# Layer 1's keys and values projected during the routing, and expert rows scattered to their tokens and loaded per batch

## The edit

- Layer 1's values are projected in the tail of attention 0 and behind it, its keys between the router's transposes and logits. The bias of the values is no longer added to them; it is turned through the output projection and added to that bias. The context is loaded into buffers of the second expert's weights, which are loaded once the projections are done.
- The index list now also gives each expert row its token and its rank (first or second expert). GpSimd scatters each chunk's result to that row of DRAM, four chunks behind the gathers. After the last chunk eight plain loads bring the rows back, batch by batch.
- VectorE combines batches 0 and 1 (batch 1 after the queries of batch 0), GpSimd batches 2 and 3; the statistics and reciprocal roots follow per batch, later ones without ScalarE.
- The transposes of the last block's quantised weights run between the down products of the last chunk.
- In the last block, rounding goes through int8 on GpSimd (first block of x on VectorE) and, for the product, on VectorE and ScalarE; gate, up and transposes have more buffers, the loops are unrolled, the greatest value is reduced in two parts, and GpSimd adds the residual.
- The sigmoid of the clip factors is built from Exp, and its use and that of the gates moves behind the opening of attention 0.

```diff
...
     xn_v = xn_dram.rearrange("(b t p) d -> b p t d", p=P, t=TB)
-    eo_v = eo_dram.rearrange("(c r p) d -> c p r d", p=P, r=CH // P)
+    eo_v = eo_dram.rearrange("(k b t p) d -> b k p t d", k=2, t=TB, p=P)
...
@@ -459,32 +467,41 @@
...
+            def later_values(b):
+                sp.wait_ge(s("a_v1"), 2 * (b + 1))
+                sp.dma_start(v_dram[1, b], v_two[b % 2]).then_inc(s(f"v1_put{b % 2}"), 16)
+
+            def later_keys(b):
+                sp.wait_ge(s("d_kv"), 2 * (b + 1))
+                for m in range(KD):
+                    sp.dma_start(k_dram[1, b, m, 1:3].rearrange("c p n -> p c n"), k_two[b % 2][:, m, :, :].bitcast(F32)).then_inc(s(f"kv_put{b % 2}"), 16)
+                    sp.dma_start(k_dram[1, b, m, 0], k_two[b % 2][:, m, 0, :].bitcast(F32)).then_inc(s(f"kv_put{b % 2}"), 16)
+
...
@@ -536,7 +553,14 @@
                         stack(L, b + 1, 2)
 
             attention(0)
-            sp.wait_ge(s("d_misc"), DVE_MISCS[0, END[-1]])
+            sp.wait_ge(s("pe_pv"), weighed_by(0, NB - 2, NU - 1, TB - 1))
+            for m in range(KD):
+                sp.wait_ge(s(f"q_put{m}"), q_put_done(0, NB - 1))
+            context_in(0)
+            context_in(1)
+            sp.wait_ge(s("pe_pv"), weighed_by(0, NB - 1, NU - 1, TB - 1))
...
@@ -546,8 +570,13 @@
 
             weights(0, 0)
             for b in range(NB):
+                later_values(b)
+            for b in range(NB):
                 sp.wait_ge(s("d_xna"), TB * (b + 1))
                 sp.dma_start(xn_v[b], xn_all[:, TB * b:TB * (b + 1), :]).then_inc(s("xn_put"), 16)
+            for b in range(NB):
+                later_keys(b)
+            sp.wait_ge(s("pe_kv"), 4 * NB)
...
             for b in range(NB):
...
+                    if L and b == 1:
+                        combine(2)
+                        combine(3)
+
+                def combine(b):
+                    g.wait_ge(s(f"taken{b}"), 32)
+                    rows, done = x_res[:, TB * b:TB * (b + 1), :], 4 * (b - 2)
+                    share = cT_b.rearrange("p k n -> p (k n)").rearrange("p (t d) -> p t d", d=D)
+                    for k in range(2):
+                        nc.gpsimd.tensor_tensor(share, gbuf[b][:, k], wts[:, k, TB * b:TB * (b + 1)].unsqueeze(2).broadcast_to([P, TB, D]), ALU.mult).then_inc(s("p_cmb"), 1)
+                        g.wait_ge(s("p_cmb"), done + 2 * k + 1)
+                        nc.gpsimd.tensor_tensor(rows, rows, share, ALU.add).then_inc(s("p_cmb"), 1)
+                        g.wait_ge(s("p_cmb"), done + 2 * k + 2)
 
...
@@ -641,8 +688,17 @@
                 g.wait_ge(s("p_wq"), n + 1)
 
 
+            def scatter(c):
+
+                g.wait_ge(s("d_eo"), c + 2)
+                for r in range(NR):
+                    j = c * NR + r
+                    nc.gpsimd.indirect_dma_start(out=eo_dram, out_offset=bass.IndirectOffsetOnAxis(ap=dest_i[:, j:j + 1], axis=0),
+                                                 in_=eo_sb[c % 2][:, r, :], in_offset=None).then_inc(s(f"eo_put{c % 2}"), 16)
+
             g.wait_ge(s("xn_put"), 16 * NB)
-            g.wait_ge(s("d_rev"), 1)
+            g.wait_ge(s("v1_put1"), 16 * NB // 2)
+            g.wait_ge(s("d_rev"), 2)
             for c in range(NE):
                 if c >= 2:
                     g.wait_ge(s("pe_xt"), c - 1)
@@ -652,42 +708,62 @@
                                                  in_offset=bass.IndirectOffsetOnAxis(ap=rev_i[:, j:j + 1], axis=0)).then_inc(s(f"xp_in{c % 2}"), 16)
                 if 1 <= c < 4:
                     quantise(c - 1)
-            for i in range(2):
-                g.wait_ge(s(f"eo_put{i}"), 16 * NE // 2)
-
-            for i in range(NT):
-                if i >= 8:
-                    g.wait_ge(s("d_cmb"), i - 7)
-                for k in range(2):
-                    nc.gpsimd.indirect_dma_start(out=gbuf[:, 2 * (i % 8) + k, :], out_offset=None, in_=eo_dram,
-                                                 in_offset=bass.IndirectOffsetOnAxis(ap=pos_i[:, k, i:i + 1], axis=0)).then_inc(s(f"taken{i % 8}"), 16)
+                if c >= 4:
+                    scatter(c - 4)
+            for c in range(NE - 4, NE):
+                scatter(c)
...
+            def later_value(n):
+
+                b, half = n // 2, n % 2
+                if n == 0:
+                    pe.wait_ge(s("later_in"), 16 * 7)
+                if half == 0:
+                    pe.wait_ge(s(f"ctx2_in{b}"), 16)
+                if n >= 4:
+                    pe.wait_ge(s("a_v1"), n - 3)
+                for j in range(2):
+                    tile = 2 * half + j
+                    for k in range(KD):
+                        ins = nc.tensor.matmul(ps[:, n % 4, j * D:(j + 1) * D], cT_four[b][:, k, tile * P:(tile + 1) * P], wvT[1][:, k, :],
+                                               start=k == 0, stop=k == KD - 1)
+                ins.then_inc(s("pe_kv"), 1)
+
+            def later_key(n):
+
+                b, m = n // 2, n % 2
+                if n >= 2:
+                    pe.wait_ge(s("d_kv"), n - 1)
+                for k in range(KD):
+                    ins = nc.tensor.matmul(ps[:, 6 + m, :], wkT[1][:, k, m * P:(m + 1) * P], cT_four[b][:, k, :], start=k == 0, stop=k == KD - 1)
+                ins.then_inc(s("pe_kv"), 1)
 
             def attention(L):
...
+                    if L == 0 and name in VALUES_IN_END:
+                        later_value(VALUES_IN_END.index(name))
 
             attention(0)
+            for n in range(len(VALUES_IN_END), 2 * NB):
+                later_value(n)
 
...
                     pe.wait_ge(s("d_xna"), TB * (gp + 1))
                     for t in range(TB):
                         ins = nc.tensor.transpose(ps[:, 2 * (gp % 2) + k, t * P:(t + 1) * P], xn_all[:, TB * gp + t, k * P:(k + 1) * P], ident[:, :])
                     ins.then_inc(s("pe_mt"), 1)
+                later_key(2 * gp)
                 pe.wait_ge(s("a_mt"), 2 * gp + 2)
                 for t in range(TB):
                     for k in range(KD):
                         tt = TB * gp + t
                         ins = nc.tensor.matmul(ps[:, 4, NE * tt:NE * (tt + 1)], xpT[gp % 2][:, k, t * P:(t + 1) * P], wrT[:, k, :], start=k == 0, stop=k == KD - 1)
                 ins.then_inc(s("pe_lg"), 1)
-
+                later_key(2 * gp + 1)
...
+            pe.wait_ge(s("d_bvb"), 1)
+            for k in range(KD):
+                ins = nc.tensor.matmul(ps[:, 3, 0:D], bvb[:, k, :], woT[1][:, k, :], start=k == 0, stop=k == KD - 1)
+            ins.then_inc(s("pe_bo"), 1)
             pe.wait_ge(s("p_count"), 1)
             pe.wait_ge(s("d_sel"), 1)
+            pe.wait_ge(s("d_kv"), 2 * NB)
             nc.tensor.matmul(ps[:, 5, 0:P], earlier[:, :], routing[:, 7, :], start=True, stop=True)
...
+            def turn_weights(n):
+
+                kind, j, k = TURNS[n]
+                pe.wait_ge(s("p_wq"), 2 if kind == "row" else 3)
+                if n >= 2:
+                    pe.wait_ge(s("a_wq"), n - 1)
+                bank = ps[:, n % 2, :].bitcast(BF16)
+                if kind == "row":
+                    for it in range(NI):
+                        w = ILAST if it == NI - 1 else P
+                        ins = nc.tensor.transpose(bank[:, it * P:it * P + w], wq_bf[0:w, j, it, k * P:(k + 1) * P], ident_bf[0:w, 0:w])
+                else:
+                    for it in range(j, k):
+                        w = ILAST if it == NI - 1 else P
+                        for o in range(KD):
+                            ins = nc.tensor.transpose(bank[0:w, ((it - j) * KD + o) * P:((it - j) * KD + o + 1) * P], wdq_bf[:, o, it * P:it * P + w], ident_bf[:, :])
+                ins.then_inc(s("pe_wq"), 1)
+
             def chunk(c, i, cc, rest=2):
                 for f in range(NF):
                     down(c, f)
@@ -932,6 +1037,8 @@
                         up(c, i, f + 2)
                     elif rest:
                         up(c + 1, 1 - i, f + 2 - NF)
+                    if rest == 0 and f < len(TURNS):
+                        turn_weights(f)
                 if rest == 2:
...
 
             def turn(b):
 
-                pe.wait_ge(s("a_q3"), b + 2)
+                if b:
+                    pe.wait_ge(s("p_qx"), b)
+                else:
+                    pe.wait_ge(s("d_qx"), 1)
+                if b >= 2:
+                    pe.wait_ge(s("a_qt"), b - 1)
                 for k in range(KD):
                     for i in range(TB):
-                        ins = nc.tensor.transpose(ps[:, 0, :].bitcast(BF16)[:, k * S + i * P:k * S + (i + 1) * P], qx_b[:, i, k * P:(k + 1) * P], ident_bf[:, :])
+                        ins = nc.tensor.transpose(ps[:, b % 2, :].bitcast(BF16)[:, k * S + i * P:k * S + (i + 1) * P], qx_b[b % 2][:, i, k * P:(k + 1) * P], ident_bf[:, :])
                 ins.then_inc(s("pe_qt"), 1)
 
-            def up(b, last=False):
+            GATE, UP = (2, 3, 6), (4, 5, 7)
+
+            def up(b):
```

(198 more changed lines are left out.)

283 lines of the change are left out of this document (127 added, 156 removed).

## What the kernel has to compute

```python
def _L0_ffn_ref(x, Wr, W1, W2):
    ...
    logits = xf @ Wr.T
    topk_vals, topk_idx = jax.lax.top_k(logits, TOP_K)
    w = jax.nn.softmax(topk_vals.astype(jnp.float32), axis=-1).astype(x.dtype)
    idx_flat = topk_idx.reshape(-1)
    w_flat = w.reshape(-1)
    sort_idx = jnp.argsort(idx_flat)
    rev = sort_idx // TOP_K
    sw = w_flat[sort_idx]
    perm = xf[rev]
    S = perm.shape[0]
    chunks = perm.reshape(Ne, S // Ne, Ds)
    h = jax.nn.gelu(jnp.einsum('ecd,edf->ecf', chunks, W1), approximate=False)
    eo = jnp.einsum('ecf,efd->ecd', h, W2).reshape(S, Ds)
    out = jnp.zeros((N, Ds), dtype=x.dtype).at[rev].add(eo * sw[:, None])
...
def _L1_ffn_ref(x, clip_x, clip_down, w_gate, w_up, w_down):
    ...
    xq = _act_fake_quant(x, clip_x[0])
    gate = jnp.einsum('bsh,ih->bsi', xq, _weight_fake_quant(w_gate))
    up = jnp.einsum('bsh,ih->bsi', xq, _weight_fake_quant(w_up))
    h = _act_fake_quant(jax.nn.silu(gate) * up, clip_down[0])
    return jnp.einsum('bsi,hi->bsh', h, _weight_fake_quant(w_down))
x = x + jnp.tanh(g_xattn[0]) * _L0_xattn_ref(_layernorm(x, axis=-1), ctx_1024, ctx_1024, mask_BxS2_ik0, ...)
x = x + jnp.tanh(g_ffn[0]) * _L0_ffn_ref(_layernorm(x, axis=-1), L0_ffn_Wr, L0_ffn_W1, L0_ffn_W2)
x = x + jnp.tanh(g_xattn[1]) * _L1_xattn_ref(_layernorm(x, axis=-1), ctx_1024, ctx_1024, ...)
x = x + jnp.tanh(g_ffn[1]) * _L1_ffn_ref(_layernorm(x, axis=-1), ...)
```

## Baseline

| | us |
|---|---|
| median of 3 runs | 989.29 |
| lowest and highest | 989.25, 991.96 |
| the profiled execution's own time | 983.74 |
| span of its profile | 982.0 |
| TensorE matmul busy | 793.4 (81%) |
| VectorE busy | 653.5 (67%) |
| ScalarE busy | 531.3 (54%) |
| GpSimd busy | 143.1 (15%) |

### One profiled run, no edit

One profiled execution on the slowest core, in us unless ns is written; L12 is line 12 of the kernel. 1 busy time (PEld: TensorE's weight loads), 2 busy tenths in 40 slices (PEclk: granted clock), 3 DMA queues, 4 the chain that ended last, 5 costly groups with the idle time before them and its releaser, 6 DMA issues.

```text
span 982.0 us, 11872 instructions
## 1 busy us (share of the span) xinstructions
PE 793.4 (81%) x4182; PEld 428.0 (44%) x4182; DVE 653.5 (67%) x1031; ACT 531.3 (54%) x740; POOL 143.1 (15%) x127
## 2 busy tenths in 40 slices
PE   6688989999976438999999876378999999971736
PEld 3342333333335437888887743123333333330214
DVE  6477888888614576555555357298888888516887
ACT  2146777767751225677776411136767777742843
POOL 1063110000000066111100075302200000000000
PEclk9789999999986559999999988659999999975977
DMA  8862533243007213333340169633243243000002
GB/s 278 249 245 66 147 105 102 68 142 99 2 1 257 88 53 119 129 129 129 128 150 23 43 246 395 189 97 97 79 119 88 77 117 98 2 1 0 0 1 86
DMA packets 56967, 109.18 MB, mean 111 GB/s; under 512 B 7705, under 2 KB 30105, under 8 KB 55378
## 3 DMA queue, kind: packets, MB, share of 16 engines
q1 hardware_dynamic: 48258, 95.11, 31.3%
q0 software_dynamic: 3072, 8.39, 2.7%
q10 hardware_dynamic: 5584, 4.98, 1.5%
HBM read 68.08 MB, written 39.86 MB: 110 GB/s over the span
## 4 chain that ended last, share of the span: by engine, by line
PE 64%; DVE 18%; ACT 7%; issue 5%; DMA 3%; SPq 2%; POOL 0%; ACTq 0%; DVEq 0%; POOLq 0%
PE ps L821 12%; PE ps L805 9%; PE ps L911 7%; PE ps L922 6%; PE ps L794 6%; DVE arena L1343 4%; PE ps L740 3%; PE ps L730 3%; PE ps L923 3%; ACT arena L1102 3%; PE ps L753 2%; DMA arena<-ctxT 2%; PE ps L748 2%; PE ps L881 1%; PE ps L681 1%
## 5 line engine op out<-in xcount | busy, mean ns | idle before, releaser
L1343 DVE TENSOR_REDUCE arena<-ps 128x2 f32<-128x1024 f32 x256 | 310.4, 1223 | 85.6 <-PE ps L794 81.8
L1102 ACT ACTIVATE arena<-ps 128x1024 f32<-128x1024 f32 x256 | 259.7, 1023 | 91.3 <-PE ps L805 91.2
L821 PE MATMUL ps<-arena 128*32 128x512 f32 x1024 | 139.4, 617 | 6.7 <-ACT arena L1102 6.3
L794 PE MATMUL ps<-k_stack,q_stack 49*128 49x512 f32 x512 | 113.4, 444 | 23.8 <-ACT arena L1102 9.4
L805 PE MATMUL ps<-q_stack,k_stack 51*128 51x512 f32 x512 | 127.7, 499 | 2.9 <-DVE arena L1343 2.6
L805 PEld LDWEIGHTS ps<-q_stack,k_stack 51*128 51x128 f32 x512 | 48.2, 186 | 136.8 <-issue 121.4
L911 PE MATMUL ps<-k_stack,q_stack 128*128 128x512 f32 x384 | 100.7, 398 | 2.4 <-DVE k_stack L1526 2.4
L922 PE MATMUL ps<-q_stack,k_stack 128*128 128x512 f32 x256 | 94.7, 403 | 8.0 <-DVE k_stack L1543 5.7
L1543 DVE TENSOR_TENSOR k_stack<-arena,k_stack 128x512 fp32r<-128x512 f32 x64 | 46.8, 732 | 78.3 <-ACT k_stack L1163 78.3
L911 PEld LDWEIGHTS ps<-k_stack,q_stack 128*128 128x128 f32 x384 | 68.8, 191 | 17.2 <-DVE k_stack L1526 2.8
L651 POOL DMA_INDIRECT arena<-normalised,rev_i x32 | 31.8, 994 | 294.3 <-DVE rev_i L1502 221.0
(11 more groups left out here) (202 smaller groups left out, 994.9 us busy)
## 6 DMA issues: line engine op xcount, KB each, us to landing
arena<-L_ffn_W SPq DMA_DIRECT2D x16, 1024.0 KB, 6.9
q_stack<-q_parts SPq DMA_DIRECT2D x64, 192.0 KB
k_stack<-k_parts SPq DMA_DIRECT2D x64, 192.0 KB
k_parts<-arena SPq DMA_DIRECT2D x16, 512.0 KB, 5.0
q_parts<-arena SPq DMA_DIRECT2D x16, 512.0 KB, 2.8
values<-arena SPq DMA_DIRECT2D x6, 1024.0 KB, 7.6
arena<-values SPq DMA_DIRECT2D x6, 1024.0 KB, 6.6
arena<-ctxT SPq DMA_DIRECT2D x8, 512.0 KB, 10.0
```

Of the source, the lines that this page charges most:

```text
L794: ins = nc.tensor.matmul(ps[:, bank(L, name) + i, :], qs[rows, u, pr, qt * P:(qt + 1) * P], ks[rows, u, pr, :], start=True, stop=True)
L821: ins = nc.tensor.matmul(ps[GW * j:GW * (j + 1), PV, :], v_augs[b % 2][:, k, HU * u + j, :], pt[:, k, j, :], start=k == 0, stop=k == TB - 1)
L1102: nc.scalar.activation(pt[:, k, pr:HU:HP, :], ps[:, bank(L, name):bank(L, name) + 2, :], ACT.Exp, scale=DH ** -0.5).then_inc(s("a_pair"), 1)
L1343: v.tensor_reduce(nmax[:, pr:HU:HP, qt], ps[:, bank(L, name):bank(L, name) + 2, :], axis=AX.X, op=ALU.max, negate=True).then_inc(s("d_pair ...
```

## Measured

The edit saved 1.1% of the run time.

| | before | after |
|---|---|---|
| median of the timed runs, us | 990.58 | 980.22 |
| lowest and highest, us | 989.25, 991.96 | 979.63, 980.4 and one disturbed run of 996.02 |
| ratio to before | | 0.9893, 95% interval 0.987 to 0.9917 |
| span of the profiled execution, us | 982.0 | 977.9 |

The change made the kernel faster, by 1.1%, where 2.7% had been forecast. Taken by a line of 2%, that counts as the same speed, to which the prediction gave a chance of 0.03. The profiled execution of the kernel before (983.74 us) was quicker than every timed one of it, so the two traces show only 4.1 of the 10 us between the medians; what follows accounts for those 4.1.

What follows compares the result with a forecast made beforehand. Behind the experts only a serial chain was taken to bound the kernel; layer 1's attention stays TensorE bound. Sum: -32 + 2 - 3 + 15 - 9 = -27 us, so 962 us, range 948 to 981.

Steps and rivals of the forecast that it cites:

- the greatest term: Between the last expert rows and layer 1's first query transpose: a shorter serial chain, 32 us saved.
- Turned weights: Transposes of the last block's weights, moved into the last expert chunk: save perhaps 3 us in front of 567.
- the -32 us: Saving behind the experts: first query transpose near 585 instead of 617.68.
- The short path from the experts to attention: Behind the experts: four scatters (4 to 5 us), landing (3), 1 MB load (7), four tiles combined and root (8).
- Projections in the routing: Layer 1's key and value matmuls, 18 us for all four batches, partly in idle TensorE time: 15 us lost in routing.
- The stores in front of the normalised rows: Ten more MB before or beside those rows; in the slower case value and key stores cause 30 us of hold-up.
- Attention of layer 1: Stays TensorE bound and should keep its length; in the slower case GpSimd's combining stalls VectorE there by 12 us.
- Batch 1's combination before the first maximum: On VectorE while the stacked queries travel: about 2 us too long for that gap.
- The last block: One batch of the gated product falls from 9.25 us to near 8; with cheaper int8 rounding, 9 us saved in all.

## Looking back

### Why the prediction was wrong

The prediction said 962 us (948 to 981) against 989.29, a gain of 27 us; measured were 980.22 against 990.58, a gain of 10. The direction and the greatest term were right, and the result lies just inside the range. One step had the wrong sign and carries the miss: moving the transposes of the quantised weights into the last expert chunk was to save 3 us, and it cost 27. The stages below are from one trace of each kernel, which are 4.1 us apart in all.

- **Turned weights: forecast -3 us, measured +27.3 in the last chunk. This is the main cause.** The prediction took the transposes of the last block's weights as a little TensorE work that moves from one place to another, and left out where ScalarE's copy of each turned block stands. In step f of the last expert chunk ScalarE's program had gelu(f), cast, copy of turned block f, then gelu(f+1). Block f is turned only after TensorE is through down(f) and up(f+2), so gelu(f+1), whose input had been ready since up(f+1), waited behind a copy that wasn't, and down(f+1) waited for gelu(f+1). The lead of two steps that kept TensorE busy was gone: ScalarE sat idle for 4.2 and 3.7 us before two of these copies, the step between them took 6.2 us, and the last chunk 50.4 us where it had taken 23.1. With each copy one step later and all else the same, the chunk took 26.4 us and the kernel 957.63 us; with the transposes back behind the chunk, 23.1 and 955.04 us; and this part alone, put into the kernel before, made that one slower, 1019.63 us against 988.69. The price of the transposes and copies in the chunk is the 3.3 us between 26.4 and 23.1. The other 24 are the lost lead; while TensorE waited, the granted clock was 0.83 instead of 1.00, and 6 of the 24 are the same TensorE work taking longer. The Trainium skill, "PSUM — Partial Sum Buffer", section "Engine vs sequencer instructions", calls the queues of ScalarE, VectorE and GpSimd "strict FIFO". The trace agrees for ScalarE: a gelu whose input had long been ready started at 552.82, behind the copy of 552.18.
- **Counted twice.** The 6.4 us of transposes and copies behind the last chunk were already missing from the new path that gave the -32 us, so the extra -3 should have been 0 even with a good order. With the transposes put back behind the chunk, the way from the last addition of expert rows to the first query transpose took 23.2 us against 22.5 with them inside.
- **The short path from the experts to attention: forecast 24 us from the last rows to the first query transpose, measured 21.2.** It was four scatters of 0.97 us, 2.4 us to land, 5.0 for the load of batch 0, then the combination and the root. Before, the way took 57.1 us, 36 more. This mechanism was right and its size nearly so. It began 32 us later than before, 27.3 of them from the last chunk and 4.9 from the stages ahead of it.
- **Projections in the routing: forecast +15, measured +4.9 up to the last expert chunk.** The prediction took 5.63 us for keys and 3.47 us for values to be the price of two batches, at the low clock, and came to 18 us for all four. The rows are those of one batch; the keys of the four batches begin at 567.0, 576.0, 587.3 and 598.4 us. All four took 34 us before (keys 20, values 14) and 28 after, at full clock (keys 14, values 14); the values, 0.22 us a matmul in both, had been at full clock already. That these 28 us cost only 4.9 has two causes. TensorE had room: it was busy for 12.5 of the 20 us from 280 to 300 before, and for 19.2 after. And the granted clock stayed at 1.00 (2.4 GHz) from 300 to 320 us where it had been 0.53 (near 1.2 GHz): in each router group the logits took 1.69 instead of 3.58 us and the transposes 0.87 instead of 1.81, which with ScalarE's copy, now hidden, paid for the keys. A group took 6.1 us before and after. With the projections' matmuls left out the clock fell to 0.50 there, a group took 6.4 us, and the next step began only 3.8 us earlier. The 4.9 is itself loose: in three other kernels with the same program up to the last chunk VectorE's addition at the start of that chunk came 2.6, 1.4 and 0.5 us earlier than in the changed kernel. The stores in front of the normalised rows delayed nothing that shows.
- **Attention of layer 1: forecast as long as before, measured +8.6 us, of which 3.4 are explained.** VectorE bounds its first part, and got more to do and to wait for. Two operations on 128x16, usually 0.19 us, took 1.82 and 2.14 while GpSimd combined batches 2 and 3. With that combining left out both waits were gone, and the attention was 3.4 us shorter. The cause of the other 5.2 us stays open. The trace has the eight statistics and the reciprocal root of batches 2 and 3 between VectorE's maxima; they stand on the chain of waits, were not there before and take about that long. But the granted clock was also lower there (0.74 from 678 to 698 us, against 1.00 in the answering stretch before), and a stretch of low clock went with as much elsewhere: in the kernel before with only the turned weights moved, this attention has the same program as before and took 258.0 us, against 247.8, with the clock at 0.50 for 20 us of it. Batch 1's combination before the first maximum cost 1.9 us, as forecast (2).
- **The last block: forecast -9, measured -10.9.** A batch took 7.9 us instead of 9.25, forecast 8. Which of the changes to this block gave how much was not tested.

With the order of the copies put right the change is worth 31 to 34 us (957.63 and 955.04 us against 988.69), which is more than the forecast 27. That the forecast comes so near without this step is in part luck: in these two traces the routing was taken 10 us too dear and the attention 9 us too cheap, and these nearly cancel.

### What to carry to other kernels

Work put into the idle time of a software-pipelined loop has to be placed in every engine's program, and the test is the consumer's: an instruction that waits for this step's late product must not stand in front of one that feeds the next step. Let it lag by one step: here that took the last chunk from 50.4 to 26.4 us. And before a small piece of work is tucked in beside a loop, ask whether there is a place where it is nearly free already: behind the chunk, while the last rows were scattered and loaded, the same transposes and copies cost 0.7 us at most.

Before a difference between two stages is explained, look at the same stage in another execution of the same program. The attention of layer 1 took 247.8 and 258.0 us with one program, which is more than the 8.6 us that there were to explain.

### What the runs showed of the hardware

- Added TensorE work can be nearly free where it keeps the clock up. 14 us of key matmuls in the routing, at a granted clock of 1.00, left the four groups at 24.6 us, where they took 24.4 without them at 0.53.
- A small VectorE operation on SBUF can wait for the whole of a GpSimd operation: 2.14 us for 128x16 elements beside GpSimd tensor_tensor operations of 1.89 and 2.35 us, 0.18 without them. VectorE's reductions from PSUM beside the same operations kept their 9.12 us for eight. The Trainium skill, "SBUF — State Buffer", section "Who interferes with whom", says that a VectorE instruction with two SBUF inputs contends with a GpSimd instruction that reads SBUF, that in a 2-port mode the one that issues first takes the shared ports for its whole instruction, and that tensor_reduce never contends on trn2. The traces agree for the operation with two inputs (1.82 us against 0.19) and for the reductions. The one that took 2.14 us has one SBUF input, and no run here shows whether it ran in a 2-port mode.
